# Low halves all on VectorE, and another order at a pair's first steps

## What was changed

VectorE's code gets a function `low_of`. In the graph turns it makes the low halves of `h1` and of the p=1 states, which GpSimd made; the counter `first_lo_made` goes. In the pairs the low half no longer follows its high half at once at the first steps: for stream 0's first step it is held back, and with it that of the last step of the pair before, until the first cell of stream 1 is done.

```diff
--- before.py
+++ after.py
@@ -233,7 +233,6 @@
         tanh_made = counter("tanh_made")
         state_made = counter("state_made")
         state_hi_made = counter("state_hi_made")
-        first_lo_made = counter("first_lo_made")
         state_lo_made = counter("state_lo_made")
         ones_made = sem("ones_made")
         res_in = sem("res_in")
@@ -373,9 +372,7 @@
 
         def low_made(done):
 
-            if done <= STEPS_BEFORE[2]:
-                return first_lo_made, seen(done)
-            return state_lo_made, seen(done - STEPS_BEFORE[2])
+            return state_lo_made, seen(done)
 
         def last_pairs_step(s, pair):
 
@@ -482,13 +479,6 @@
             nc.gpsimd.memset(eps[:], EPS)
             nc.gpsimd.memset(minus_half[:], -0.5)
 
-            def first_lstm_low(s):
-
-                pool.wait_ge(state_hi_made, seen(s.done))
-                alone(pool)
-                nc.gpsimd.tensor_tensor(seq_cols(seq_lo, s), shaped(state[:, s.stream], 1), seq_cols(seq_hi, s).bitcast(F32),
-                                        ALU.subtract).then_inc(first_lo_made, 1)
-
             pool.wait_ge(wqk_hi_made, 1)
             nc.gpsimd.tensor_tensor(wqk_lo[:], wqkv[:, 0:2 * D], wqk_hi[:].bitcast(F32), ALU.subtract).then_inc(wqk_lo_made, 1)
 
@@ -498,20 +488,8 @@
                 nc.gpsimd.tensor_tensor(lo, w_half[:, n], hi.bitcast(F32), ALU.subtract).then_inc(wt_lo, 1)
 
             for g in graph_turns(pool):
-                if exists(g, 3):
-
-                    pool.wait_ge(h1_hi, seen(g.times(1, -2)))
-                    alone(pool)
-                    cols = bass.ds(g.times(GC, -3 * GC), GC)
-                    nc.gpsimd.tensor_tensor(seq_lo[:, cols], h1[:, g.ring(2, -3)],
-                                            seq_hi[:, cols].bitcast(F32), ALU.subtract).then_inc(h1_lo, 1)
                 for n in weights_now(g):
                     weights_lo(n)
-                if exists(g, 4) and g.number < NG:
-                    first_lstm_low(first_lstm_step(g))
-                if exists(g, 5) and g.number > NG:
-                    first_lstm_low(first_lstm_step(g, 5))
-            first_lstm_low(first_lstm_step(Turn(NG + 4), 5))
             nc.gpsimd.memset(v_aug[:, :, :, :, HD:HD + 1], 1.0).then_inc(ones_made, 1)
 
             def inverse_deviation(norm, g, graphs=slice(0, GB), later=0):
@@ -839,12 +817,14 @@
                 alone(dve)
                 into = seq_cols(seq_hi, s) if s.last else shaped(state_hi[:, stream], s.p)
                 nc.vector.tensor_copy(into, shaped(state[:, stream], s.p)).then_inc(state_hi_made, 1)
-                if s.p > 1:
-                    low = seq_cols(seq_lo, s) if s.last else shaped(state_lo[:, stream], s.p)
-                    dve.wait_ge(state_hi_made, seen(s.done))
-                    alone(dve)
-                    nc.vector.tensor_tensor(low, shaped(state[:, stream], s.p), into.bitcast(F32),
-                                            ALU.subtract).then_inc(state_lo_made, 1)
+
+            def low_of(s):
+                hi, low = (seq_cols(seq_hi, s), seq_cols(seq_lo, s)) if s.last else (
+                    shaped(state_hi[:, s.stream], s.p), shaped(state_lo[:, s.stream], s.p))
+                dve.wait_ge(state_hi_made, seen(s.done))
+                alone(dve)
+                nc.vector.tensor_tensor(low, shaped(state[:, s.stream], s.p), hi.bitcast(F32),
+                                        ALU.subtract).then_inc(state_lo_made, 1)
 
             def lstm_step(s, pair):
 
@@ -860,8 +840,14 @@
                 elif step == 2 * SKIPS - 1:
                     for n in (HEAD, HEAD + 1, HEAD + 2):
                         attention_slot(n)
+                if s.first and s.stream == 1:
+                    if step_before(step_before(s, pair), pair):
+                        low_of(step_before(step_before(s, pair), pair))
+                    low_of(step_before(s, pair))
                 if not (s.last and s.stream == 1) or s.p == SKIPS and pair.number == 1:
                     state_of(s)
+                    if not (s.first and s.stream == 0):
+                        low_of(s)
 
             def weights_hi(n):
                 dve.wait_ge(wt_half, seen(n + 1))
@@ -883,19 +869,26 @@
                 if exists(g, 5) and g.number < NG:
 
                     state_of(first_lstm_step(g, 5))
+                    low_of(first_lstm_step(g, 5))
                 if exists(g, 3):
                     dve.wait_ge(h1_out, seen(g.times(1, -2)))
                     alone(dve)
-                    nc.vector.tensor_copy(seq_hi[:, bass.ds(g.times(GC, -3 * GC), GC)],
-                                          h1[:, g.ring(2, -3)]).then_inc(h1_hi, 1)
+                    cols = bass.ds(g.times(GC, -3 * GC), GC)
+                    nc.vector.tensor_copy(seq_hi[:, cols], h1[:, g.ring(2, -3)]).then_inc(h1_hi, 1)
+                    dve.wait_ge(h1_hi, seen(g.number - 2))
+                    alone(dve)
+                    nc.vector.tensor_tensor(seq_lo[:, cols], h1[:, g.ring(2, -3)], seq_hi[:, cols].bitcast(F32),
+                                            ALU.subtract).then_inc(h1_lo, 1)
                 if exists(g, 5) and g.number >= NG:
 
                     state_of(first_lstm_step(g, 5))
+                    low_of(first_lstm_step(g, 5))
                 for n in weights_now(g):
                     weights_hi(n)
                 if exists(g, 4):
                     cell_of(first_lstm_step(g))
             state_of(first_lstm_step(Turn(NG + 4), 5))
+            low_of(first_lstm_step(Turn(NG + 4), 5))
 
             def stats_of(norm, g, b, src):
 
```

## The program it belongs to

```python
h = relu(einsum('ts,bsh->bth', adj, x @ Wg0 + bg0))
h = relu(einsum('ts,bsh->bth', adj, h @ Wg1 + bg1))
for p in range(1, 5):
    nw = T // p
    wins = h[:, :nw * p, :].reshape(B * nw, p, H)
    last = _lstm_last(Wih[p - 1], Whh[p - 1], bih[p - 1], bhh[p - 1], wins)
    h = h.at[:, arange(nw) * p + (p - 1), :].set(last.reshape(B, nw, H))
...
x = layernorm(x + h)
...
scores = einsum('bhid,bhjd->bhij', q, k) / sqrt(HEAD_DIM) + mask
out = einsum('bhij,bhjd->bhid', softmax(scores), v)
x = layernorm(x + out)
```

## Baseline

| what | before |
|---|---|
| time, median of 3 runs (lowest to highest) | 501.76 us (501.38 to 502.29) |
| profiled execution: its time / its span | 503.11 us / 501.4 us |
| PE busy | 482.9 us (96%) |
| VectorE (DVE) busy | 392.4 us (78%) |
| ScalarE (ACT) busy | 369.4 us (74%) |
| GpSimd (POOL) busy | 222.0 us (44%) |
| GpSimd's low half of `h1` (L506), 30 to 185 us, x14 | 1615 ns each |
| GpSimd's low half of a p=1 state (L489), x16 | 1369 ns each |
| VectorE's low half of a p=2 state (L846) | 690 ns each |

### Its profile

How to read it: one execution, slowest core, us unless ns; L and a number is a source line. 1 busy time by engine, 2 the same in 40 slices (tenths; PEclk the granted TensorE clock), 3 DMA queues, 4 the chain that set the end, 5 groups by cost and what they waited for, 6 DMA issues and landing times. The chain is left out here.

```text
span 501.4 us, 10205 instructions
## 1 busy us (share of the span) xinstructions
PE 482.9 (96%) x3284; PEld 416.2 (83%) x3284; DVE 392.4 (78%) x970; ACT 369.4 (74%) x787; POOL 222.0 (44%) x330
## 2 busy tenths in 40 slices
PE   7899999989999999999999999989999999999994
PEld 6788888868888899999878778779888998889884
DVE  1478888777787877777777788898989998889884
ACT  2577777776667666666755645589999999999995
POOL 1246655760000000000000115457999999999855
PEclk9999999999999999999999999989999999999997
DMA  7511210000000000000000000000111221111102
GB/s 180 158 42 46 60 45 1 0 24 1 0 0 2 0 1 2 1 1 0 2 0 2 0 22 22 21 22 24 43 44 44 64 65 44 44 43 44 41 26 65
DMA packets 29973, 15.62 MB, mean 31 GB/s; under 512 B 960, under 2 KB 29920, under 8 KB 29920
## 3 DMA queue, kind: packets, MB, share of 16 engines
q1 hardware_dynamic: 28896, 14.36, 10.0%
q10 hardware_dynamic: 1024, 0.61, 0.5%
HBM read 10.76 MB, written 4.19 MB: 30 GB/s over the span
## 5 line engine op out<-in xcount | busy, mean ns | idle before, releaser
L629 ACT ACTIVATE late<-bank,gate_bias 128x512 f32<-128x512 f32 (+1 forms) x252 | 142.9, 636 | 16.4 <-PE bank L1123 13.1
L560 POOL TENSOR_TENSOR early<-seq_hi,seq_lo 128x512 f32<-128x512 f32 x16 | 21.3, 1330 | 174.4 <-DVE seq_lo L846 174.4
L635 ACT ACTIVATE late<-late 128x512 f32<-128x512 f32 (+1 forms) x72 | 41.9, 582 | 75.4 <-DVE late L827 43.9
L1035 PE MATMUL bank<-seq_hi,wih_hi 128*128 128x512 f32 (+1 forms) x240 | 90.5, 377 | 0.5 <-ACT late L629 0.2
L1040 PE MATMUL bank<-seq_lo,wih_hi 128*128 128x512 f32 (+1 forms) x240 | 88.2, 367 | 0.0
L1036 PE MATMUL bank<-seq_hi,wih_lo 128*128 128x512 f32 (+1 forms) x240 | 87.8, 366 | 0.0
L725 ACT ACTIVATE late<-late,neg_max 128x128 f32<-128x128 f32 x256 | 81.5, 394 | 2.8 <-DVE neg_max L976 1.8
L836 DVE SCALAR_TENSOR_TENSOR late<-late 128x512 f32<-128x512 f32 (+1 forms) x72 | 48.1, 668 | 28.2 <-ACT late L635 17.0
L1283 PEld LDWEIGHTS bank<-early,late 128*128 128x128 f32 x512 | 63.3, 192 | 1.8 <-issue 0.2
L1283 PE MATMUL bank<-early,late 128*128 128x64 f32 x512 | 64.3, 269 | 0.0
L823 DVE SCALAR_TENSOR_TENSOR late<-late 128x512 f32<-128x512 f32 (+1 forms) x72 | 53.3, 740 | 9.3 <-ACT late L629 9.1
(11 more groups left out here) (104 smaller groups left out, 1017.1 us busy)
## 6 DMA issues: line engine op xcount, KB each, us to landing
early<-in_x SPq DMA_DIRECT2D x31, 256.0 KB, 2.8
out_x<-late SPq DMA_DIRECT2D x15, 256.0 KB, 2.3
early<-in_L_gnn_Wih SPq DMA_DIRECT2D x1, 768.0 KB, 7.3
early<-in_L_gnn_Whh SPq DMA_DIRECT2D x1, 768.0 KB, 9.0
early<-in_x ACTq DMA_DIRECT2D x1, 256.0 KB, 3.3
early<-in_L_gnn_Wih SPq DMA_DIRECT2D x1, 256.0 KB, 4.2
wqkv<-in_L_gnn_W ACTq DMA_DIRECT2D x1, 192.0 KB, 6.5
out_x<-late SPq DMA_DIRECT2D x1, 192.0 KB, 2.0
```

What stands on the lines that cost most here:

```text
L629: nc.scalar.activation(gates[:, s.stream, gate, 0:COLS[s.p]], bank[:, gates_at(s, pair) + gate, 0:COLS[s.p]], ACT.Tanh, bias=gate_bias[:, ...
L1035: nc.tensor.matmul(dst, hi, x_hi, start=start, stop=False)
```

## On the chip

Change in run time: -0.58%.

| what | before | after |
|---|---|---|
| time, median of 9 runs (lowest to highest) | 501.76 us (501.38 to 505.41) | 498.83 us (497.6 to 500.79) |
| ratio of the times, 95% interval | | 0.9942 (0.9924 to 0.996) |
| profiled execution: its time / its span | 503.11 us / 501.4 us | 499.09 us / 497.0 us |
| PE busy | 482.9 us | 479.9 us |
| VectorE busy | 392.4 us | 396.0 us |

The kernel is 0.6% faster, with 0.4% to 0.8% inside the interval. First, two groups of the page after, L814 the state product and L801 a product of the cell; the same groups had 668 ns (L836) and 740 ns (L823) before. Each mean mixes tiles of 512 and of 336 columns.

The account below looks back on a forecast made before the run. TensorE was taken to bound the time between steady stages, VectorE's queue the last graph turns and p=3. 501.8 - 1.5 - 1.6 + 0.2 - 0.2 gave about 498.7, stated as 499.1 us for partial absorption, range 497.0 to 501.4.

Parts of the forecast that it names:

- the drain's 1.5 us: Last graph turns: without GpSimd's subtractions VectorE's instructions are no longer stretched, h1 halves come earlier; 1.5 us gained.
- p=3's 1.6: First steps of p=3's pairs: tanh covers the idle 0.61 us; four pairs give 0.3 to 0.6 us each, 1.6 us.
- the last pair's 0.2: Last pair of p=4: the new order at its first steps gives perhaps 0.2 us.
- the 1.7 and 2.4 us forecast: Drain of the graph turns: the last h1 halves, for which TensorE waits, come 1.7 us (high) and 2.4 us (low) earlier.
- the forecast counted 0.2 us: VectorE's drain, now with its own low halves, adds 0.2 us to the time.
- The stretching itself: Drain: GpSimd's subtractions stretch VectorE's state product to 1.77 us and cast to 1.49; without them about 0.7 and 0.45.
- the feared case that VectorE becomes the limit of each graph turn: Graph turns, one way to the other side: VectorE sets their pace; with the drain 503.5 us; slower was given 0.10.
- about 5.5 of 6.1: Steady graph turns stay TensorE's, with about 5.5 of 6.1 us per turn filled on VectorE.
- That p=2 would hide everything: First steps of p=2's pairs: TensorE hides what the new order saves, so no gain is counted there.
- stream 0's held-back low half would take something back: First steps in p=3: stream 0's low half comes 0.5 us later and takes back part of the gain.
- The other feared case: Every first step: the later low half stalls TensorE 0.5 us or more; ten pairs give 503.5 us; slower was given 0.10.

## Afterwards

### Why the prediction was right, and what in it was not

The main cause of the measured gain is the order at the pairs' first steps: stream 1's cell now runs ahead of the two low halves, so ScalarE's tanh runs beside them. VectorE had stood idle before stream 1's first state, 0.61 us in p=3 and 0.76 us with 512 columns; now it is 0 in p=3, and 0.15 us in the first pair of p=2. With this order alone the kernel took 498.37 us, a ratio of 0.9902; with the low halves moved to VectorE alone 503.04 us, 1.0016 (0.9992 to 1.0039); and with everything but the cell put back behind the low halves 501.89 us, 0.9989. The cell's place is not all of it: that last kernel still entered p=4 with 0.9 us of lead, by stream 0's earlier high half, where the whole change had 3.05 us; it then lost part of it in the last pair.

The forecast was 499.1 us and 498.83 us came, but its terms were mis-sized in opposite directions: the drain's 1.5 us was 0.4, p=3's 1.6 was 2.8, the last pair's 0.2 was 0.95. So the close agreement is partly luck.

- The drain of the graph turns was to give 1.5 us: without GpSimd's subtractions the halves of h1 would come earlier, and TensorE waited for them. They did come earlier, though by less than the 1.7 and 2.4 us forecast: the last high half ended at 101.84 us against 102.79 before, the last low half at 102.68 against 104.54 (GpSimd). But the gain measured in the trace is 0.4 us (from VectorE's first state product to TensorE's first state product of p=2 86.80 us against 87.21). In the two other kernels that have all low halves on VectorE, the clock fell in the drain, and it took 88.1 us. What held TensorE moved: 1.33 us for the high half of h1 before, 2.06 us for a gate bank after, which comes free behind VectorE's cell and ScalarE's tanh. That cell came no earlier than before (100.82 against 100.70 us), since VectorE makes two low halves ahead of it. With the p=1 states' low half given back to GpSimd, TensorE waited 1.44 us there, and the drain became 0.78 us shorter; that kernel took 496.96 us, but 1.8 us of its lead over the whole change were there before the first state product.
- VectorE's loop of cell, tanh and state in the last turns grew from 2.86 to 3.46 us by the low half in it, where the forecast counted 0.2 us and let VectorE end the drain about where it did. Its first state product of p=2 came 1.1 us later (112.98 against 111.89 us). TensorE did not feel it: from the wait above to its first state product of p=2, at 115.03 us, it ran without an idle row.
- The stretching itself was read rightly: a state product fell from 1.77 to 0.69 us where GpSimd had run beside it. The Trainium skill's page SBUF — State Buffer, section Who interferes with whom, says that a VectorE instruction with two SBUF inputs contends with a GpSimd instruction that reads SBUF, and that the second to issue waits. The trace before agrees as to the length (1.77 against 0.69 us). It was simply no time on the path: in the steady graph turns TensorE was full, eight of them took 46.61 us before and after, and VectorE's 18 us of shorter instructions went unused. With that, the feared case that VectorE becomes the limit of each graph turn did not come: it is busy 4.9 of 5.8 us a turn (the forecast said about 5.5 of 6.1).
- That p=2 would hide everything held: the lead over before stood at 0.16 us through all of p=2.
- p=3 was to give 1.6 us, four pairs with 0.3 to 0.6 us each. It gave 2.8 us. The forecast counted only the idle 0.61 us, less what the held-back low half takes; VectorE's stretch from stream 1's last state of one pair to its first of the next became 0.84 us shorter (3.40 against 4.24), since the cell also starts 0.23 us sooner behind the cast than the low half did. The first pair, entered from p=2, gave 1.1 us, for there stream 0's high half also comes ahead of a 512-column low half; TensorE's wait of 0.69 us for it is gone. The second and third gave about 0.7 us each. The fourth gave only 0.3 us; just before it a low half of the third pair started 0.52 us late behind its high half. The same pause stands at the same low half in both other kernels with all low halves on VectorE, and in neither kernel that leaves some of them to GpSimd and has the new order; the kernel before had one of 0.50 us at a low half of p=2, where TensorE had work. That speaks against chance, but what makes the pause stays open. The order alone gave 3.9 us in all from p=2 to the first scores where the whole change gave 3.4.
- That stream 0's held-back low half would take something back was right, but not everywhere as small as it looks in p=3. Between two pairs of p=3 TensorE's weight load now waits 0.26 us for it, where it waited 0.78 us for stream 1's high half. At the first steps of p=3 and p=4 TensorE itself waits 0.55 and 0.43 us for it, and 0.6 us of lead were lost in p=4's first pair. The other feared case, 0.5 us or more at all ten pairs, did not come.
- The last pair of p=4 was to give 0.2 us and gave 0.95. There, from 290 to 327 us, the chain of waits of before ran through VectorE nearly all the way. VectorE's own lead grew from 2.7 to 3.75 us at the first steps (state products at 284.52 and 295.64 us before, at 281.85 and 291.89 after), by the covered wait of 0.76 us and more. TensorE got 0.3 us of it there, and 0.6 us only at the last step, where its weight load's wait for the first norm of GpSimd fell from 1.02 to 0.41 us.

What remains open: the runs of the changed kernel spread over 3.2 us, and the traces differ by up to 1.8 us in when the graph turns get going (26.42 to 28.23 us) and by a drop of the clock in one place or another. The spread goes with the clock: the three runs of the changed kernel with a mean granted clock of 0.988 to 0.99 took 499.98 to 500.79 us, the three with 0.997 took 497.6 to 499.09. So from the times alone it is not shown that the order alone is faster than the whole change (intervals 0.987 to 0.9934 and 0.9924 to 0.996). The fixed points within each trace are the firmer evidence, though each kernel has one trace.

### What to carry to other kernels

Between two instructions of one queue that are tied by another engine's answer (cell, tanh, state), put work that nobody waits for yet; here it paid almost the whole gain, and only in the stages where that queue set the pace. Before moving work off a stretched or contended engine, write down where in the other queue it lands, and which instruction behind it the limiting engine waits for: a low half of 0.6 us ahead of a cell that TensorE's gate bank waited for cost TensorE about 0.6 us, while the same low half in each turn of a 2.86 us loop cost VectorE its full length every turn and TensorE nothing. And when a waited-for value is made earlier, look for the next wait at the same place, and subtract it from the gain.

### What the runs showed of the hardware

- TensorE's clock fell to the lower level, 1.2 GHz, behind short gaps, but not behind all of them. A wait of 2.06 us in the drain was followed by matmuls 0.43 us apart in the two kernels that have all low halves on VectorE and the cell behind the low halves (the old order, and the one with the cell put back), and by matmuls at full pace in the profiled run of the whole change, with the same gap of 2.06 us. For the pace, the page TensorE: Matmul & The Clock Gate of the Trainium skill, section Wait — 56ns, not 53.3ns?, gives 426.7 ns between starts at 512 columns in the cold state and 215.7 ns in the warm one; the trace agrees for the cold state with 0.43 us and shows 0.23 us for the warm one. A gap thus costs more than its length: six matmuls at 0.43 us instead of 0.23 us are 1.2 us, and the stretch up to p=2 took 88.1 us in these two against 86.8 in the whole change.
- The profiled runs of before, of the order alone and of the kernel with the p=1 states' low halves on GpSimd showed the lower clock not in the drain but at the start of the attention (0.91 from 322 to 342 us). All six traces have a wait of 1.39 us there, behind the first scores; in three of them the clock fell. From the first scores to the end these took 176.1, 176.5 and 175.9 us; the other three kernels, with the clock at 1.00 there, took 175.3 us each. The whole change showed the lower clock in neither place. So about 0.8 us of the difference between its trace and that of before go with the clock, and no run shows them to be a merit of the change.
